# Routing tokens to two of eight experts: one sorted row per token in runs of four, fetched by an indirect gather

## The chip, the cores and the metric

One core of a Trainium2 chip runs the whole program. The metric is the device time in microseconds, from the program's first to its last instruction and a little around it. TensorE is PE in the profile, VectorE DVE, ScalarE ACT, GpSimd POOL, SyncE SP. SP and POOL also issue the transfers; an indirect transfer, whose rows are named by a list of numbers in SBUF, is issued by POOL alone.

## What is computed

Two blocks, both added to their input: a graph attention over 64 graphs of 128 nodes, then a mixture of experts over their 8192 tokens.

```python
h = input @ W;  e = leaky_relu(h @ (a1 + a2))          # per node
att = softmax(where(adj > 0, e, NEG));  out = elu(att @ h)
...
gate_logits = xf @ Wg + bg
top_w, top_i = top_k(gate_logits, 2);  top_w = softmax(top_w)
for e in range(8):
    h = gelu(xf @ W1[e] + b1[e])
    out += w_dense[:, e] * (h @ W2[e] + b2[e])
x = x + gnn(layernorm(x), adj);  x = x + ffn(layernorm(x))
```

D is 128, the hidden width H is 512, everything is float32.

## The kernel before, in words

The program has three stages, written out by hand for each engine; the engines meet at semaphores alone, and each engine takes its instructions in order.

**Front.** 16 batches of 4 graphs go through a software pipeline of 22 steps (`for t in range(STEPS)`): in step t batch t is loaded and its statistics are taken, batch t-1 is normalized, t-2 has its attention weights, t-3 its result, t-4 its second norm (into `pay`, the row that the experts will read, with two columns more, TOKEN and SECOND), and t-5 its gate logits. In the same steps ACT and POOL split the 8 experts' first weights into a high and a low part (`w_parts`: `w_high` by ACT, `w_low` by POOL, one expert a step from t = 2), and SP stores them to `w_dram`; SP waits for `w_low` before it loads the next expert's raw weights.

**Routing.** After every second batch (the last two: after each) DVE runs `choose` (the two best experts of each token by maxima, and a running count per expert, `upto`) and `place` (the row of each token in each expert's region of `rows_dram`). PE adds the counts over the partitions in between (`seated`). POOL then writes each token's row twice, once per expert, with one indirect scatter for each graph and expert (L374): 128 scatters of 128 rows. At the end DVE works out the expert and start of each quad of 512 rows, SP pads the regions' ends (L277) and waits until all rows are written.

**Quads.** 39 quads of 512 rows, each of one expert: SP loads `xg` (512 rows in one piece, L293) and the expert's weights; PE turns `xg` (`turn`, L840), ACT and DVE split it (`xT_hi`, `xT_lo`), PE does the first layer (`up`, L848 to L851), ACT the gelu, PE the second layer (`down`, L858), DVE adds the bias (`yT`), PE turns it back (`back_turn`, L864), DVE copies it (`y_sb`), POOL scatters it to `y_dram` in 4 indirect transfers (L382). `find_dest` on DVE finds their rows (`which`, `dest`). In turn i of PE's loop `back_turn(i-2)` and `turn(i+1)` stand between `up(i, 1)` and `down(i-1, 1)`.

**End.** Both results of each token are loaded, weighted and added to x.

Of the kernel before, what the change touches and what calls it, by code (L numbers as in the profile page):

```python
# [5 lines left out]
ALU = mybir.AluOpType  # L6
# [13 lines left out]
def gat_moe(nc, x, adj, W, a, Wg, bg, W1, b1, W2, b2, out):  # L20
# [24 lines left out]
    with ExitStack() as ctx:  # L45
# [6 lines left out]
        rows_dram = nc.dram_tensor("rows_dram", (E * REGION + SPARE * QUAD, ROW), F32, kind="Internal").ap()  # L52
        w_dram = nc.dram_tensor("w_dram", (E, P, 2, H), F32, kind="Internal").ap()
        y_dram = nc.dram_tensor("y_dram", (K * T + (E + E) * QUAD, D), F32, kind="Internal").ap()
        y_load = y_dram[0:K * T, :].rearrange("(k b g n) d -> b k n g d", k=K, g=G, n=N)
# [34 lines left out]

        WR = 2
        w_raw = sb("w_raw", [P, WR, H])
        w_parts = sb("w_parts", [P, WR, 2, H], F32R)
# [20 lines left out]
        SLOTS = 6  # L114
# [3 lines left out]
        MOST = 2 * G  # L118
# [5 lines left out]
        chosen = sb("chosen", [P, K, MOST, E])  # L124
        member = sb("member", [P, E, MOST + 1])
        upto = sb("upto", [P, E, MOST + 1])
        reset = sb("reset", [P, E, MOST + 1])
        seat = sb("seat", [P, MOST, E])
        picked = sb("picked", [P, K, MOST, E])
        row = sb("row", [P, K, MOST])  # L130
        row_i = sb("row_i", [P, K, B], I32)
        base_i = sb("base_i", [P, E], I32)
        base = sb("base", [P, E])
# [4 lines left out]

        pad_i = sb("pad_i", [P, E, TILES], I32)
        y_buf = sb("y_buf", [P, E * TILES * ROW])  # L140
        pad = y_buf[:].rearrange("p (e t c) -> p e t c", e=E, t=TILES)
        AHEAD = 4
        y_in = [y_buf[:, k * AHEAD * G * D:(k + 1) * AHEAD * G * D].rearrange("p (a g d) -> p a g d", a=AHEAD, g=G)
# [5 lines left out]
        quads = sb("quads", [P, 4, E])  # L149
        quads_i = sb("quads_i", [P, 2, E], I32)  # L150
        past = sb("past", [P, 2, E, NR])
        expert = sb("expert", [P, NR])
        expert_i = sb("expert_i", [P, NR], I32)
        start_f = sb("start_f", [P, NR])
        start_i = sb("start_i", [P, NR], I32)
        pad_row = sb("pad_row", [P, E], I32)

        LOADS = 3
# [18 lines left out]
        pad_step, spare_out, pad_made, pads_out = sem("pad_step"), sem("spare_out"), sem("pad_made"), sem("pads_out")  # L177
# [14 lines left out]
        route, scanned, seated, placed = sem("route"), sem("scanned"), sem("seated"), sem("placed")  # L192
        token_set = sem("token_set")
        sent = [sem(f"sent{i}") for i in range(SLOTS)]
        counts, experts_known = sem("counts"), sem("experts_known")
# [13 lines left out]


        GROUPS = [(j, j + 2) for j in range(0, NB - 2, 2)] + [(NB - 2, NB - 1), (NB - 1, NB)]
# [29 lines left out]
        def _(sp):  # L241
# [6 lines left out]
            for t in range(NB):  # L248
# [15 lines left out]
                if t == 2:  # L264
                    sp.wait_ge(pad_step, 3)
                    sp.dma_start(rows_dram[E * REGION:E * REGION + SPARE * QUAD, :].rearrange("(e p t) c -> p e (t c)", p=P, t=TILES),
                                 pad[:, 0:SPARE].rearrange("p e t c -> p e (t c)")).then_inc(spare_out, 16)


            sp.wait_ge(pad_made, 1)  # L270
            sp.wait_ge(experts_known, 1)
            regs = [sp.alloc_register(f"row_at{i}") for i in range(8)]
            of_expert = [sp.alloc_register(f"weights_of{i}") for i in range(4)]
            sp.load(regs[0:8], pad_row[0:1, 0:8])
            for e in range(E):
                at = sp.snap(regs[e], min_val=0, max_val=E * REGION - QUAD)
                sp.dma_start(rows_dram[bass.ds(at, QUAD), :].rearrange("(p t) c -> p (t c)", t=TILES),  # L277
                             pad[:, e].rearrange("p t c -> p (t c)")).then_inc(pads_out, 16)
            for s in range(SLOTS):
                sp.wait_ge(sent[s], 16 * K * G * used(s))  # L280
            sp.wait_ge(pads_out, 16 * E)
            sp.wait_ge(spare_out, 16)
            for r in range(WR):
                sp.wait_ge(w_out[r], 16 * E // WR)
            for i in range(NQ):
                if i % 4 == 0:
                    sp.load(regs[i % 8:i % 8 + 4], start_i[0:1, i:i + 4])
                    sp.load(of_expert[0:4], expert_i[0:1, i:i + 4])
                s = i % LOADS
                wait(sp, gT_done, i - LOADS + 1)  # L290
                wait(sp, dest_made, i - LOADS + 1)
                at = sp.snap(regs[i % 8], min_val=0, max_val=E * REGION + (SPARE - 1) * QUAD)
                sp.dma_start(xg[:, s].rearrange("p t c -> p (t c)"),  # L293
                             rows_dram[bass.ds(at, QUAD), :].rearrange("(p t) c -> p (t c)", t=TILES)).then_inc(xg_in[s], 16)
# [11 lines left out]
            def fetch(j):  # L306
                for k in range(K):
                    sp.dma_start(y_in[k][:, j % AHEAD], y_load[j, k]).then_inc(y_rows_in[k][j % AHEAD], 16)  # L308
# [12 lines left out]
        def _(pool):  # L321
# [6 lines left out]
            pool.memset(reset[:], 1.0)  # L328
            pool.memset(member[:], 0.0)
            pool.iota(rev_i[:], pattern=[[-1, E]], base=E, channel_multiplier=0)  # L330
            pool.iota(base_i[:], pattern=[[REGION, E]], base=0, channel_multiplier=0)
            pool.iota(token_i[:], pattern=[[P, B]], base=0, channel_multiplier=1)
            pool.iota(quad_i[:], pattern=[[1, NR]], base=0, channel_multiplier=0)
            pool.iota(pad_i[:], pattern=[[QUAD, E], [1, TILES]], base=K * T, channel_multiplier=TILES)
# [4 lines left out]
            pool.memset(reset[:, :, 0:1], 0.0)  # L339
            for dst, src in ((rev[:], rev_i[:]), (base[:], base_i[:]), (token[:], token_i[:]), (quad[:], quad_i[:])):  # L340
                last = pool.tensor_copy(dst, src)
            last.then_inc(tables_made, 1)
            pool.memset(y_buf[:], 0.0).then_inc(pad_step, 1)
            pool.wait_ge(pad_step, 1)
            pool.memset(pad[:, :, :, SECOND:SECOND + 1].rearrange("p e t c -> p e (t c)"), -1.0)
            pool.tensor_copy(pad[:, :, :, TOKEN], pad_i[:]).then_inc(pad_step, 1)
            pool.wait_ge(pad_step, 2)
            pool.tensor_copy(pad_i[:], pad[:, :, :, TOKEN]).then_inc(pad_step, 1)
            pool.wait_ge(tables_made, 1)

            for t in range(STEPS):
# [5 lines left out]
                if t == 3:  # L357
                    pool.wait_ge(spare_out, 16)
                    pool.tensor_scalar(pad[:, :, :, TOKEN], pad[:, :, :, TOKEN], float(E * QUAD), None, ALU.add
                                       ).then_inc(pad_made, 1)  # L360
                if 0 <= t - 4 < NB:
                    j = t - 4
                    wait(pool, sent[j % SLOTS], 16 * K * G * (j // SLOTS))
                    pool.tensor_copy(pay[:, j % SLOTS, :, TOKEN], token[:, j * G:(j + 1) * G]).then_inc(token_set, 1)
                n = group_ending(t - 5)
                if n is not None:
                    start, end = GROUPS[n]
                    pool.wait_ge(placed, n + 1)
# [133 lines left out]
        def _(dve):  # L502
# [64 lines left out]
            for t in range(STEPS):  # L567
# [124 lines left out]
                if n is not None:  # L692
                    dve.wait_ge(logit_copied, j5 + 1)
                    choose(n)
                    place(n)
# [206 lines left out]
```

## Time and profile before

| | |
|---|---|
| runs | 584.42 us median of 3 (584.24 to 585.73) |
| profiled execution | 584.07 us; span 582.3 us |
| PE busy | 396.8 us (68%) |
| POOL busy | 318.3 us (55%) |
| DVE busy | 293.6 us (50%) |
| ACT busy | 265.2 us (46%) |
| chain that ended last | PE 53%, POOL 12%, DVE 12%, issue 7%, ACT 7% |

Busy shares are means over stages that differ. The page's slices show PE at one to seven tenths in the first 220 us, idle around 230 us, then full until 526 us; so each stage has to be read by itself.

### The profile page before, as it was taken

Reading aid. Unit: us, or ns where it says so; the run is one execution under the profiler, and the core shown is the slowest. Engines: PE = TensorE matmul, PEld = TensorE weight load, DVE = VectorE, ACT = ScalarE, POOL = GpSimd, SP = SyncE. Lnnn points to the kernel's source line nnn. Section 1 sums busy time; section 2 is a strip of 40 time slices with the busy share of each in tenths; the row PEclk is TensorE's granted clock in tenths of the full one; section 3 lists DMA queues with packets and bytes.
Section 4 is the critical chain, followed back from the end, with each engine's and each line's share of the span. In section 5 each row is a group of like instructions: output and inputs, shape, how many; then the busy total and the mean of one; then the engine's idle time right before and its main releaser. Section 6 shows DMA issues by size and latency. Waiting matters only on the chain.

```text
span 582.3 us, 7412 instructions
## 1 busy us (share of the span) xinstructions
PE 396.8 (68%) x1710; PEld 286.7 (49%) x1710; DVE 293.6 (50%) x1136; ACT 265.2 (46%) x568; POOL 318.3 (55%) x351
## 2 busy tenths in 40 slices
PE   1476465565574220099999999999999999993000
PEld 1465465465474220066666666666666666661000
DVE  3588888898887533023333333333333333321795
ACT  3467565474574100054444444444444444440553
POOL 4011477777777777403555555555555555566454
PEclk9968785686777555579999999999999999998555
DMA  7554326341111114465655666665666655511997
GB/s 228 169 173 163 105 73 204 100 142 47 52 50 47 50 50 157 139 210 168 183 190 189 188 186 194 177 194 185 184 191 194 186 188 182 182 60 50 290 340 235
DMA packets 88346, 91.65 MB, mean 157 GB/s; under 512 B 8712, under 2 KB 69808, under 8 KB 88304
## 3 DMA queue, kind: packets, MB, share of 16 engines
q1 hardware_dynamic: 79216, 72.42, 41.3%
q0 software_dynamic: 9088, 18.76, 9.3%
q8 instruction: 15, 0.25, 0.2%
q14 instruction: 27, 0.22, 0.2%
HBM read 60.02 MB, written 31.13 MB: 157 GB/s over the span
## 4 chain that ended last, share of the span: by engine, by line
PE 53%; POOL 12%; DVE 12%; issue 7%; ACT 7%; SPq 4%; DMA 4%; POOLq 0%; ACTq 0%; DVEq 0%
PE bank L858 22%; POOL rows_dram L374 11%; PE bank L848 6%; PE bank L850 6%; PE bank L851 6%; ACT xn L424 3%; PE bank L840 3%; PE bank L864 3%; SPq L308 3%; PE bank L802 2%; DMA y_buf<-y_dram 2%; PE bank L788 2%; SPq L316 1%; POOL y_dram L382 1%; PE bank L795 1%
## 5 line engine op out<-in xcount | busy, mean ns | idle before, releaser
L382 POOL DMA_INDIRECT y_dram<-y_sb,dest x156 | 151.2, 969 | 144.4 <-DVE y_sb L753 105.8
L487 ACT ACTIVATE act_h<-bank,b_cols 128x512 f32<-128x512 f32 x156 | 107.1, 687 | 139.5 <-PE bank L851 139.0
L858 PE MATMUL bank<-act_h,w_now 128*128 128x512 f32 x312 | 158.8, 592 | 0.0
L374 POOL DMA_INDIRECT rows_dram<-pay,row_i x128 | 126.7, 990 | 46.1 <-issue 36.5
L848 PE MATMUL bank<-xT_hi,w_now 128*128 128x512 f32 x156 | 123.9, 794 | 0.7 <-ACT xT_hi L477 0.7
L724 DVE TENSOR_TENSOR xT_lo<-bank,xT_hi 128x512 fp32r<-128x512 f32 x39 | 27.0, 692 | 114.2 <-ACT xT_hi L477 114.2
L745 DVE TENSOR_SCALAR yT<-bank,b_cols 128x512 f32<-128x512 f32 x39 | 29.3, 751 | 73.3 <-PE bank L858 73.3
L850 PE MATMUL bank<-xT_lo,w_now 128*128 128x512 f32 x156 | 62.7, 402 | 0.0
L851 PE MATMUL bank<-xT_hi,w_now 128*128 128x512 f32 x156 | 62.0, 398 | 0.0
L858 PEld LDWEIGHTS bank<-act_h,w_now 128*128 128x128 f32 x312 | 55.8, 189 | 11.6 <-issue 1.4
L788 PE MATMUL bank<-ident,xn 128*128 128x128 f32 x64 | 15.5, 387 | 51.0 <-ACT xn L424 51.0
L848 PEld LDWEIGHTS bank<-xT_hi,w_now 128*128 128x128 f32 x156 | 30.1, 193 | 37.6 <-issue 36.0
L850 PEld LDWEIGHTS bank<-xT_lo,w_now 128*128 128x128 f32 x156 | 30.1, 193 | 36.8 <-issue 36.1
L840 PE MATMUL bank<-ident,xg 128*128 128x128 f32 x156 | 24.4, 281 | 24.9 <-DMA xg<-rows_dram 24.9
L757 DVE SCALAR_TENSOR_TENSOR x_all<-y_buf,gate,x_all 128x128 f32<-128x128 f32 x64 | 32.6, 573 | 13.3 <-DMA y_buf<-y_dram 12.9
L477 ACT ACTIVATE xT_hi<-bank 128x512 fp32r<-128x512 f32 x39 | 23.3, 597 | 29.6 <-PE bank L840 26.4
L355 POOL TENSOR_TENSOR w_parts<-w_raw,w_parts 128x512 fp32r<-128x512 f32 x8 | 10.2, 1269 | 47.4 <-ACT w_parts L463 47.4
L788 PEld LDWEIGHTS bank<-ident,xn 128*128 128x128 f32 x64 | 9.9, 192 | 53.0 <-ACT xn L424 53.0
L497 ACT ACTIVATE y_buf<-y_buf,gate 128x128 f32<-128x128 f32 x64 | 20.4, 390 | 32.0 <-DMA y_buf<-y_dram 32.0
L424 ACT ACTIVATE xn<-x_all,back,rstd 128x128 f32<-128x128 f32 x64 | 26.3, 481 | 15.7 <-DVE back L635 15.7
L851 PEld LDWEIGHTS bank<-xT_hi,w_now 128*128 128x128 f32 x156 | 29.8, 191 | 7.4
L802 PE MATMUL bank<-w_gat_s,xnT 128*128 128x129 f32 x128 | 31.2, 420 | 1.7 <-ACT xnT L436 1.7
(133 smaller groups left out, 621.0 us busy)
## 6 DMA issues: line engine op xcount, KB each, us to landing
w_now<-w_dram SPq DMA_DIRECT2D x39, 512.0 KB, 4.8
xg<-rows_dram SPq DMA_DIRECT2D x39, 260.0 KB, 3.5
w_now<-in_L_ffn_W_dram SPq DMA_DIRECT2D x39, 256.0 KB, 2.7
y_buf<-y_dram SPq DMA_DIRECT2D x32, 256.0 KB, 4.6
x_all<-in_x_dram SPq DMA_DIRECT2D x16, 256.0 KB, 4.4
adj_ring<-in_adj_dram SPq DMA_DIRECT2D x16, 256.0 KB, 3.7
w_dram<-w_parts SPq DMA_DIRECT2D x8, 512.0 KB, 3.9
out_dram<-x_all SPq DMA_DIRECT2D x16, 256.0 KB, 4.6
```

The source lines that it names most:

```text
L374: pool.indirect_dma_start(rows_dram, bass.IndirectOffsetOnAxis(ap=row_i[:, k, j * G + g:j * G + g + 1], axis=0), pay[:, j % SLOTS, g, :], ...
L382: pool.indirect_dma_start(y_dram, bass.IndirectOffsetOnAxis(ap=dest[:, i % DESTS, t:t + 1], axis=0), y_sb[:, i % YS, t, :], None).then_inc ...
L424: last = act.activation(xn[:, j % 2, g, :], x_all[:, j * G + g, :], ACT.Identity, bias=back[:, j % 2, 0, g:g + 1], scale=rstd[:, j % 2, 0, ...
L487: act.activation(act_h[:, i % 2, c], bank[1 + c][:], ACT.Gelu, bias=column(b1_cols, which_expert, c)).then_inc(gelu_done, 1)
L757: last = dve.scalar_tensor_tensor(x_all[:, j * G + g, :], y_in[0][:, j % AHEAD, g, :], gate[:, 0, j * G + g:j * G + g + 1], x_all[:, j * G ...
L788: last = pe.transpose(bank[0][:, g * N:(g + 1) * N], xn[:, j % 2, g, :], ident[:])
L802: last = pe.matmul(bank[3 + g // 2][:, g % 2 * (D + 1):(g % 2 + 1) * (D + 1)], xnT[:, g, :], w_gat_s[:], start=True, stop=True)
L840: last = pe.transpose(bank[0][:, t * P:(t + 1) * P], xg[:, q % LOADS, t, 0:D], ident[:])
L848: pe.matmul(bank[1 + c][:], w_high_c, xT_hi[:, q % 2], start=True, stop=False)
L850: pe.matmul(bank[1 + c][:], w_high_c, xT_lo[:, q % 2], start=False, stop=False)
L851: pe.matmul(bank[1 + c][:], w_low_c, xT_hi[:, q % 2], start=False, stop=True).then_inc(pre_done, 1)
L858: pe.matmul(acc, w2_now[:, q % WS, c * P:(c + 1) * P], act_h[:, q % 2, c], start=c == 0, stop=c == C - 1).then_inc(out_done, 1)
```

## The change

Each token is written once. Its row lies among the tokens of the same *pair* of experts (28 pairs) of the same group of batches, and each pair's rows begin at a multiple of four, so that a run of four rows belongs to one pair. The rank is taken per group of four batches (the last four batches: two groups of two), and `place` stands one step after `choose`. A quad is now a list of 128 runs of its expert, gathered by one indirect transfer on POOL from anywhere in `rows_dram`; both experts of a pair read the same runs. `rows_dram` is filled with blank rows by POOL first, in four stores. POOL copies each group's run counts and starts into `seg` (by expert, 14 small copies a group), and DVE finds, four quads at a time, which run each place of a quad holds (`find_runs`): the first four ahead of the quads, the others in every second turn of its loop. There are 41 quads. The scatter of y goes to two regions with places for blank rows.

```diff
-    NQ = K * T // QUAD + E - 1
+    PAIRS = E * (E - 1) // 2
+    GROUPS = [(0, 4), (4, 8), (8, 12), (12, 14), (14, 16)]
+    GROUP_ROWS = [(end - start) * G * N + PAIRS * (RUN - 1) for start, end in GROUPS]
+    SORTED = sum(GROUP_ROWS)
+    NQ = (K * SORTED + E * (QUAD - RUN)) // QUAD
...
-        SLOTS = 6
+        SLOTS = 8
-        LOADS = 3
+        LOADS = 5
...
-                sp.dma_start(xg[:, s].rearrange("p t c -> p (t c)"),
-                             rows_dram[bass.ds(at, QUAD), :].rearrange("(p t) c -> p (t c)", t=TILES)).then_inc(xg_in[s], 16)
...
+            pool.memset(blank[:], 0.0)
...
+            for n in range(BLANKS):
+                pool.wait_ge(blank_step, n + 2)
+                pool.dma_start(blanks[n], blank.rearrange("p t c -> p (t c)")).then_inc(blank_out, 16)
+                pool.wait_ge(blank_out, 16 * n + 16)
...
-                n = group_ending(t - 5)
+                n = group_ending(t - 6)
...
+                    pool.wait_ge(runs_made, n + 1)
+                    for h in range(1, E):
+                        b = h * (h - 1) // 2
+                        pool.tensor_copy(seg[:, h, n * E:n * E + h, :], runs[:, n % 2, b:b + h, :])
+                        last = pool.tensor_copy(seg[:, 0:h, n * E + h, :], runs[:, n % 2, b:b + h, :])
+                    last.then_inc(pairs_spread, 1)
...
+            def gather(q):
+                s = q % LOADS
+                pool.wait_ge(runs_known, q // MANY + 1)
+                wait(pool, gT_done, q - LOADS + 1)
+                wait(pool, dest_made, q - LOADS + 1)
+                pool.indirect_dma_start(xg[:, s].rearrange("p t c -> p (t c)"), None, run_rows,
+                                        bass.IndirectOffsetOnAxis(ap=run_i[:, q:q + 1], axis=0)).then_inc(xg_in[s], 16)
+            for q in range(LOADS):
+                gather(q)
             for i in range(NQ):
+                if i >= 1 and i + LOADS - 1 < NQ:
+                    gather(i + LOADS - 1)
                 pool.wait_ge(dest_made, i + 1)
                 pool.wait_ge(y_copied, i + 1)
...
+                link(dve.tensor_tensor(member[:, :, 1:m + 1], code[:, 0:m].unsqueeze(1).to_broadcast([P, PAIRS, m]),
+                                       codes[:].unsqueeze(2).to_broadcast([P, PAIRS, m]), ALU.is_equal))
+                size = PAIRS * (m + 1)
+                dve.tensor_tensor_scan(upto_s[:, 0:size], reset_s[:, 0 if m == MOST else 1, 0:size], member_s[:, 0:size], 0.0,
+                                       ALU.mult, ALU.add).then_inc(scanned, 1)
...
+                link(dve.tensor_tensor(picked[0], seats, offset[:].unsqueeze(2).to_broadcast([P, PAIRS, m]), ALU.add))
+                link(dve.tensor_tensor(picked[1], picked[0], per_pair(member_s, m)[:, :, 1:m + 1], ALU.mult))
+                link(dve.tensor_reduce(row[:, 0:m], picked[1].rearrange("p b g -> p g b"), AX.X, ALU.add))
...
+            def find_runs(n):
+                some_quads = slice(*PIECES[n])
+                many = PIECES[n][1] - PIECES[n][0]
+                shape = [P, many, last]
+                link(dve.tensor_tensor(past[:, 0:many], place_f[:, some_quads].unsqueeze(2).to_broadcast(shape),
+                                       seg_end[:, 0:last].unsqueeze(1).to_broadcast(shape), ALU.is_ge))
+                link(dve.tensor_tensor(past[:, 0:many], past[:, 0:many],
+                                       seg_step[:, 0:last].unsqueeze(1).to_broadcast(shape), ALU.mult))
+                link(dve.tensor_reduce(run_f[:, some_quads], past[:, 0:many], AX.X, ALU.add))
...
                     find_dest(i + 1)
+                if i % 2 == 0 and i // 2 + 1 < len(PIECES):
+                    find_runs(i // 2 + 1)
                 if q >= 0:
```

Three places in the order of the instructions follow; a row is the line, the operation, the tile written and read, its size, and the semaphores it waits for. First POOL's start. Before, the splitting of the weights (`w_parts`, here L355) follows the blank tables at once:

```order
L343 MEMSET y_buf 128x4160
L345 MEMSET y_buf 128x32 [waits pad_step]
L346 CAST y_buf<-pad_i 128x32
L348 CAST pad_i<-y_buf 128x32 [waits pad_step]
L355 TENSOR_TENSOR w_parts<-w_raw,w_parts 128x512 [waits w_high,tables_made]
```

After, where `blank` lies in `act_h` and the weights' parts in `y_buf`:

```order
L353 MEMSET act_h 128x3510
L354 IOTA blank_i 128x27
L356 MEMSET act_h 128x27 [waits blank_step]
L357 CAST act_h<-blank_i 128x27
L361 DMA rows_dram<-act_h 128x3510 [waits blank_step]
L364 TENSOR_SCALAR act_h<-act_h 128x27 [waits blank_out]
...
L366 MEMSET always 128x328 [waits blank_out]
...
L380 TENSOR_TENSOR y_buf<-y_buf 128x512 [waits w_high] x3
```

Four stores and their waits now stand ahead of the first `w_low` in POOL's queue. Second, DVE's loop over the quads, one turn (the third or so); before:

```order
L724 TENSOR_TENSOR xT_lo<-bank,xT_hi 128x512 [waits pre_done,gT_high]
L729 TENSOR_SCALAR which<-xg,expert 128x4 [waits xg_in1]
L733 TENSOR_TENSOR dest<-which,xg 128x4 [waits dest_step]
L753 COPY y_sb<-bank 128x512 [waits scattered0,y_done]
L745 ISA [waits y_done,out_done]
L745 TENSOR_SCALAR yT<-bank,b_cols 128x512
```

After, in an even turn:

```order
L794 TENSOR_TENSOR xT_lo<-bank,xT_hi 128x512 [waits pre_done,gT_high]
L799 TENSOR_SCALAR which<-xg,expert 128x4 [waits xg_in4]
L803 TENSOR_TENSOR dest<-which,xg 128x4 [waits scattered1,dest_step]
L774 TENSOR_TENSOR past<-place_f,seg_end 128x1308
L776 TENSOR_TENSOR past<-past,seg_step 128x1308 [waits route]
L778 TENSOR_REDUCE run_f<-past 128x4 [waits route]
L779 SCALAR_TENSOR_TENSOR run_i<-run_f,seg_shift,place_f 128x4 [waits route]
L825 COPY y_sb<-bank 128x512 [waits scattered2,y_done]
L815 ISA [waits y_done,out_done]
L815 TENSOR_SCALAR yT<-bank,b_cols 128x512
```

The four operations of `find_runs` have come between `dest` and the copy `y_sb`, ahead of the next `yT`. Third, the end of POOL's scatter and its first quads; before:

```order
L374 DMA rows_dram<-pay,row_i 73216x130 [waits token_set,normed2,placed]
L374 DMA rows_dram<-pay,row_i 73216x130 x7
L382 DMA y_dram<-y_sb,dest 24576x128 [waits y_copied,dest_made]
L382 DMA y_dram<-y_sb,dest 24576x128 x3
L382 DMA y_dram<-y_sb,dest 24576x128 [waits y_copied,dest_made]
```

After:

```order
L401 DMA rows_dram<-pay,row_i 13824x130 [waits token_set,normed2,placed]
L401 DMA rows_dram<-pay,row_i 13824x130 x7
L413 DMA xg<-rows_dram,run_i 128x520 [waits sent5,sent4,sent6,sent3,sent7,sent2,runs_known,sent1,sent0]
L413 DMA xg<-rows_dram,run_i 128x520 [waits runs_known] x4
L424 DMA y_dram<-y_sb,dest 44032x128 [waits y_copied,dest_made]
L424 DMA y_dram<-y_sb,dest 44032x128 x3
L413 DMA xg<-rows_dram,run_i 128x520 [waits dest_made,gT_done,runs_known]
L424 DMA y_dram<-y_sb,dest 44032x128 [waits y_copied,dest_made]
```

The load of `xg` has moved from SP's queue to POOL's: five ahead, and from then on one behind the four scatters of each quad.

## Rows read from the trace of the kernel before

**Rows 1.** Page, costliest groups; chain that ended last (start, length); POOL's timeline.
```profile
L374 POOL DMA_INDIRECT rows_dram<-pay,row_i x128 | 126.7, 990 | 46.1 <-issue 36.5
...
240.28 2.29 DMA rows_dram<-pay,row_i
243.56 2.76 DMA xg<-rows_dram
...
199.35 0.33 POOL L364 COPY pay<-token 128x4 f32<-128x4 f32 x2
```

**Rows 2.** Windows: stage, length, busy PE PEld DVE ACT POOL, PEclk, DMA share, GB/s.
```profile
164.00:241.00 77.00, 23.22 (x124) 21.23 (x122) 37.46 (x193) 17.98 (x49) 58.70 (x64) 0.59 0.24 79
253.00:526.00 273.00, 272.91 (x1069) 176.15 (x1069) 89.16 (x190) 128.26 (x192) 143.25 (x148) 1.00 0.57 176
530.00:533.00 3.00, 0.00 (x0) 0.00 (x0) 0.45 (x1) 0.00 (x0) 2.39 (x3) 1.00 0.14 45
541.00:582.00 41.00, 0.00 (x0) 0.00 (x0) 32.65 (x64) 20.44 (x64) 20.50 (x16) 0.50 1.04 297
```

**Rows 3.** Timeline of one turn of the quad loop: start, length, engine, line.
```profile
344.22 0.69 DVE L753 COPY y_sb<-bank 128x512 f32<-128x512 f32 x1
...
345.67 0.97 POOL L382 DMA_INDIRECT y_dram<-y_sb,dest  x1 [2.32 <-DVE y_sb L753]
...
346.74 0.75 DVE L745 TENSOR_SCALAR yT<-bank,b_cols 128x512 f32<-128x512 f32 x1 [1.83 <-PE bank L858]
...
348.69 0.60 PE L864 MATMUL bank<-ident,yT 128*128 128x128 f32 x4
...
349.12 0.60 PE L840 MATMUL bank<-ident,xg 128*128 128x128 f32 x4
...
349.49 0.97 POOL L382 DMA_INDIRECT y_dram<-y_sb,dest  x1 [0.30 <-issue]
...
355.80 0.60 PE L864 MATMUL bank<-ident,yT 128*128 128x128 f32 x4
```

**Rows 4.** Timelines of POOL, SP and ACT, 0 to 45 us.
```profile
3.61 3.56 POOL L343 MEMSET y_buf<- 128x4160 f32 x1
...
26.18 1.26 POOL L355 TENSOR_TENSOR w_parts<-w_raw,w_parts 128x512 fp32r<-128x512 f32 x1 [18.35 <-ACT w_parts L463]
...
27.86 0.43 SPq L260 DMA_DIRECT2D w_dram<-w_parts  x1
...
43.09 0.63 ACT L463 ACTIVATE w_parts<-w_raw 128x512 fp32r<-128x512 f32 x1
```

**Rows 5.** DMA issues: tile, queue, count, KB each, median us to landing.
```profile
xg<-rows_dram SPq DMA_DIRECT2D x39, 260.0 KB, 3.5
...
w_dram<-w_parts SPq DMA_DIRECT2D x8, 512.0 KB, 3.9
...
y_dram<-y_sb,dest POOLq DMA_INDIRECT x156, 3.7
...
rows_dram<-y_buf SPq DMA_DIRECT2D x1, 1820.0 KB, 8.6
```

**Rows 6.** Timeline of DVE in step 6; its groups by line, shapes apart.
```profile
51.32 0.29 DVE L580 BATCH_NORM_STATS2 stats<-x_all 128x6 f32<-128x128 f32 x1
...
59.95 0.22 DVE L529 TENSOR_REDUCE first<-logits 128x8 f32<-128x64 f32 x1
...
L532 DVE TENSOR_REDUCE key<-work 128x8 f32<-128x64 f32 x14 | 3.1, 220 | 0.5
...
L544 DVE TENSOR_TENSOR_SCAN upto<-reset,member 128x72 f32<-128x72 f32 x7 | 2.2, 308 | 0.2
...
L706 DVE TENSOR_TENSOR past<-quad,quads 128x320 f32<-128x320 f32 x1 | 0.5, 492 | 0.0
...
L710 DVE TENSOR_REDUCE start_f<-past 128x40 f32<-128x320 f32 x1 | 0.8, 768 | 0.0
...
L673 DVE TENSOR_REDUCE edges<-mask 128x4 f32<-128x512 f32 x16 | 10.8, 677 | 0.1
```

More of the change, by code:

```diff
@@ L39, in gat_moe @@
     assert N == P and D == P and NB % 2 == 0 and H % P == 0 and E * C + E <= P
+    assert GROUPS[-1][1] == NB and all(rows % RUN == 0 for rows in GROUP_ROWS)
     x_dram = x.rearrange("(b g) n d -> b n g d", g=G)
@@ new lines, in _ @@
+            pool.memset(always[:], 1.0)
+            pool.iota(quad_i[:], pattern=[[1, NR]], base=0, channel_multiplier=0)
+            pool.iota(place_i[:], pattern=[[P, NR]], base=0, channel_multiplier=1)
+            pool.memset(seg[:, :, 0:SEGS - 1, :].rearrange("p e s k -> p e (s k)"), 0.0)
+            pool.memset(seg[:, :, SEGS - 1:SEGS, 1:2].rearrange("p e s k -> p (e s k)"), float(SORTED // RUN)).then_inc(made, 1)
+            pool.wait_ge(made, 3)
+            for dst, src in ((quad[:], quad_i[:]), (place_f[:], place_i[:])):
+                last = pool.tensor_copy(dst, src)
@@ L351, in _ @@
+            last.then_inc(tables_made, 1)
             for t in range(STEPS):
@@ L522, in over_experts @@
                     return ap.unsqueeze(2).to_broadcast([P, m, E])
[L524 to L526 removed]
+                member = per_pair(member_s, m)
                 source = logits[:, graphs]
@@ L658, in _ @@
                                       b_gate[:].unsqueeze(1).to_broadcast([P, G, E]), ALU.add).then_inc(logit_copied, 1)
+                n = group_ending(j5 - 1)
+                if n is not None:
+                    place(n)
                 if has(3):
@@ new lines, in _ @@
+            link(dve.tensor_tensor(past_expert[:], quad[:].unsqueeze(2).to_broadcast([P, NR, E - 1]),
+                                   quads[:, 2, 0:E - 1].unsqueeze(1).to_broadcast([P, NR, E - 1]), ALU.is_ge))
+            link(dve.tensor_reduce(expert[:], past_expert[:], AX.X, ALU.add))
+            dve.tensor_copy(expert_i[:], expert[:]).then_inc(experts_known, 1)
+            last = E * SEGS - 1
+            link(dve.tensor_tensor_scan(seg_end[:], always[:], seg_len, 0.0, ALU.mult, ALU.add))
@@ L713, in _ @@
+            find_runs(0)
             dve.wait_ge(experts_known, 1)
@@ L826, in _ @@
                     wait(pe, placed, n)
[L827 to L832 removed]
+                    pe.matmul(bank[7][:, 0:PAIRS * m], lower[:], per_pair(member_s, m)[:, :, 1:m + 1], start=True, stop=False)
+                    pe.matmul(bank[7][:, 0:PAIRS * m], ones[:], per_pair(upto_s, m)[:, :, 0:m], start=False, stop=True)
+                    pe.matmul(bank[7][:, PAIRS * m:PAIRS * m + PAIRS], ones[:], per_pair(upto_s, m)[:, :, m], start=True, stop=True
+                              ).then_inc(seated, 1)
             pe.wait_ge(experts_known, 1)
```

234 lines of the change are left out of this document (114 added, 120 removed).

## The prediction

> **What bounds the kernel now.** I read the stages first (one row of the view by windows for each), then what POOL does in the first long stage, then one turn of the quad loop. Until 241 us POOL sets the end: it issues 128 scatters at 0.990 us with 36.5 us of gaps between them, 1.275 us each or 163 us in all [rows 1], while in 164 to 241 PE is busy 23.2 of 77 us and DVE 37.5 [rows 2]. The last scatter starts at 240.28 and lands 2.29 later; the load of the first quad, issued at 243.56, lands at 246.32 [rows 1], and PE starts on it. From 253 to 526 PE sets the pace: 272.91 us busy out of 273.00, at a granted clock of 1.00 [rows 2]. One quad takes 7.11 us, from one turning back of y at 348.69 to the next at 355.80 [rows 3]; 39 quads. The last 41 us move data at 297 GB/s [rows 2]; nothing in them changes. The profiled execution took 584.07 us, span 582.3 and 1.8 around it; the median of the three runs is 584.42, 0.35 more. I sum against 584.07. About 0.3% (1.7 us) is what a measurement of this kernel can tell from no change.
>
> **Fill of the blank rows (new, POOL, at the start).** Four stores of 128 x 3510 numbers (1797 KB), each waited for, then 0.5 us of marking. POOL's setup ahead of them ends at 3.61 now and has a memset of 4160 numbers in 3.56, 0.86 ns each [rows 4]. The larger tables (1284 more numbers, 1.1 us), some short iotas (0.4) and the blank memset (3510 numbers, 3.0) with its short steps (0.9) put the first store at 9.0. The nearest row is the 1820 KB store from SP: 8.6 us to landing [rows 5], with the first loads beside it. So 9.1 a piece: the fourth lands at 45.0, short setup until 46.9, and only then the first w_low (1.26) [rows 4] at 48.2. Before, that was done by 27.4 and SP's store of the weights followed at 27.86 [rows 4]. This store takes 3.9 [rows 5]; so it lands at 52.5. ACT's third copy of weights waits for it and ran at 43.09 before [rows 4]: ACT, which stands in order, stops 9.4 us there, and every engine behind it. Bounds: 1797 KB at 297 GB/s is 6.05, which takes 10.2 us off and leaves no stop; 8.6 with a whole issue of 0.97 ahead of it makes the stop 13.3. I take 8.6, as that row is the same store in the same stretch.
>
> The Trainium skill ("DMA: Bandwidth & Descriptors", "Anatomy of one DMA — SWDGE (gpsimd) path") gives a transfer from this queue 2.0 us and its bytes at 436 GB/s: an estimate of 6.1 us for a piece. By it the stop is gone and the sum is 9.4 lower; the row of 8.6 is against it, and no row here shows a plain store from POOL.
>
> **Router on DVE.** Short operations cost 0.152 us + 1.06 ns a number (64 numbers 0.220, 320 numbers 0.492), a strided reduction 1.93 ns (320 in 0.768), a scan 2.2 ns (72 in 0.308) [rows 6], and 0.03 between two. choose for 16 graphs: ten operations of 128 numbers 3.2, four short ones 0.5, member (448) 0.66, scan (476) 1.2: 5.6 us. place: six short ones 1.2, two of 448 1.3, the strided reduction 1.0, three short ones 0.4: 3.9. That is 9.5 per four batches. The wait for PE's seats goes, as place stands a step later; PE's product of 448 columns lies beside the first 3.5 us of DVE's next step, and without that cover each of the five groups would wait for it once. A step without routing takes 8.63 (51.32 to 59.95) [rows 6]. Step 16 then starts at 51.32 + 10 x 8.63 + 2 x 9.5 + 9.4 = 166.0. Steps from there bring no new batch; I take 7.5 for them. With choose (5.6), the part of step 17 ahead of place (3.5) and place (3.9), the third group is placed at 186.5.
>
> **Scatter: 64 in place of 128.** From here POOL is the chain: 0.3, 16 scatters (20.4), 14 small copies at half of 0.33 [rows 1] (2.3), 8 scatters (10.2), copies (2.3), 8 scatters (10.2): 232.2. DVE's tables after the last copies (221.9) need some 10 us by the same rates, so they end just ahead of POOL. The last scatter lands at 233.2, the gather follows at 233.4, and with 3.7 to landing (an indirect transfer amid the quads [rows 5]) PE starts at 237.1: **9.2 us sooner**. Weights no longer wait for the scatter; that lies beside it. With the fill's bounds it is 5.3 to 18.6 sooner.
>
> **Two quads more.** NQ is (2 x 8612 + 8 x 508) // 512 = 41, not 39: **14.2 us** at 7.11.
>
> **The search for runs in DVE's loop.** In every second turn four operations stand between dest and the copy y_sb. Two of 1308 numbers take 1.54 each, the reduction 1.49 (512 numbers in 0.677 [rows 6]), the last 0.2: 4.8 us with the gaps. Counted from a turning back B (341.58, one period ahead of 348.69): y_sb starts at B + 2.64, now 7.48; it takes 0.69 and yT 0.75 [rows 3], so yT ends at 8.9. PE needs it for the next turning back at 7.11: **1.8 us of stall**. No cover is left, since yT had just 1.2 us to spare (346.74 + 0.75 against 348.69 [rows 3]).
>
> **The gather in POOL's queue.** It stands behind the four scatters of the quad before. POOL starts 1.45 us after y_sb does and needs 5.09 for four (345.67 to 349.49 and one more issue [rows 3]). After a search: y_sb at 7.48, scatters from 8.93, gather(I+3) at 14.02, landed at 17.7. PE turns that quad two turns later, 0.43 into it: 14.22 + 1.8 + 0.43 = 16.45. So **1.3 us** more. Without a search the gather lands at 12.9 against 14.65: hidden, with 1.8 to spare. The landing's bounds are 2.3 (the last scatter, with little beside it [rows 1]) and 3.7; SP's load takes 3.5 [rows 5]. I take 3.7, the indirect row beside the same weight traffic. Turns 2 to 16 have 8 whole searches: 8 x 3.07 = **24.6 us** (14.4 without the late gather). The gaps do not cost clock: PE had nothing to do in 530 to 533 and the granted clock stayed 1.00 [rows 2].
>
> **Sum:** 584.07 - 9.2 + 14.2 + 24.6 = **613.7 us**.
>
> **Rivals.**
> (1) The gather lands within 2.4 us, as the last scatter does: 10.2 less, 603.5. For it: 2.29 in [rows 1]; against it, 3.5 and 3.7 in [rows 5].
> (2) The fill lands in 6 us: ACT does not stop, 604.3. For it, 297 GB/s at the end [rows 2]; against, the 8.6. This is also what the skill's figure would make of it.
> (3) The gather is dear on POOL, since each of its 128 pieces has four times the bytes. From 1.72 us of issue on (7.11 - 5.09 - 0.30) POOL sets the loop. At 1.94: 0.22 x 24 quads and 0.97 x 8 more, 627; by bytes 3.9, 9.3 a quad, some 690. Against it: both scatters have 128 pieces and cost 0.97 to 0.99 in [rows 1], so I hold to the count.
> (4) Not slower: the search hides in DVE's gaps. It decides from 1.8 us a search on down, where neither yT nor the gather is late; then the loop pays only 14.2 and the time is 589.1 at the fill I took, and no longer slower than before from a fill of 7.3 us a piece down (579.7 with none of the stop). For it: DVE idles more than half of each turn; against it, the 4.8 us from three rows, and their place ahead of y_sb.
>
> **How the numbers follow.** Main case 0.47 (its own range 606 to 620: the fill from 7.5 to 9.6, searches of 4.5 to 5.2); rival 1 0.15; rival 2 0.15; rival 3 0.12; rival 4 0.11, of which 0.05 faster, 0.03 the same, 0.03 slower. The range is 598 to 627: down to rivals 1 and 2 with a cheap rest, up to rival 3 with a doubled issue; outside stay rival 4 and the tail of rival 3. Faster 0.05, same 0.04, slower 0.91.
>
> **What would show it.** The fourth fill landing near 45 and ACT's third weight copy near 52; the first quad's data near 237; 41 quads; in every second turn up to the 16th a search of 4.8 us, PE waiting for yT 1.8 us and for xg 1.3; 7.11 per quad afterwards. I am wrong if the steps run on behind the fill, if POOL's gather takes more than 1.7 us, or if PE's waits in the early turns are missing.

## The result, and the profile after

The changed kernel takes 618.92 us (median of 4 runs, 618.53 to 621.17) against 585.08 (4 runs, 584.24 to 586.27): a ratio of 1.0585, 95% interval 1.0551 to 1.0618. It is slower, inside the forecast range of 598 to 627 and 5 us above the forecast of 613.7. The profiled execution took 619.13 with a span of 617.4, which is 35.1 us longer than the span before.

The windows of the changed kernel (columns as in [rows 2]) show where the quad loop is slower. The stretch up to 402 holds the searches, the next one does not.

```profile
233.00:402.00 169.00, 142.56 (x521) 88.89 (x522) 86.27 (x134) 64.92 (x97) 82.48 (x83) 0.95 0.43 138
402.00:565.00 163.00, 160.93 (x628) 102.82 (x627) 53.79 (x112) 72.99 (x109) 110.80 (x115) 1.00 0.54 171
```

Its chain of work that ended last, start and length, has the four stores of blank rows, the store of the weight parts that ACT waits for, the first quad's gather, and then gathers amid the loop. In [rows 1] the first quad landed at 246.32; here it lands at 229.88 + 3.44 = 233.32. The gathers that PE waits for in the loop land 3.45 to 6.48 us after their issue, where 3.7 was assumed.

```profile
8.92 9.42 DMA rows_dram<-act_h
19.09 7.11 DMA rows_dram<-act_h
26.93 5.95 DMA rows_dram<-act_h
33.60 6.22 DMA rows_dram<-act_h
43.22 3.79 DMA w_dram<-y_buf
...
229.88 3.44 DMA xg<-rows_dram,run_i
264.01 6.19 DMA xg<-rows_dram,run_i
284.26 3.45 DMA xg<-rows_dram,run_i
301.32 5.06 DMA xg<-rows_dram,run_i
337.35 6.48 DMA xg<-rows_dram,run_i
374.90 4.92 DMA xg<-rows_dram,run_i
```

The chain of waits of the changed kernel lists waiter, releaser, microseconds in all, times, longest. PE waits for the gathered quad 44.7 us, 28.3 of it once at the start, so 16.4 in eight turns of the loop. It waits for yT up to 1.8 us at a time, as forecast: 9.5 us in all, of which 0.9 stand ahead of the last turning back, in the kernel before too.

```profile
PE bank L910 <- DMA xg<-rows_dram,run_i: 44.7, 9, 28.3
PE bank L934 <- DVE yT L815: 9.5, 7, 1.8
ACT y_buf L505 <- DMA w_dram<-y_buf: 5.7, 1, 5.7
```

The costliest groups of the changed kernel, beside the scatter's row in [rows 1]: a gather costs POOL what a scatter does, in spite of four times the bytes, and the three long operations of a search, 1.51 to 1.52 us each where they are whole, make 4.55 of the 4.8 us that were forecast.

```profile
L401 POOL DMA_INDIRECT rows_dram<-pay,row_i x64 | 63.6, 994 | 20.0 <-issue 18.5 <-DVE pay L614 1.6
L413 POOL DMA_INDIRECT xg<-rows_dram,run_i x41 | 43.0, 1048 | 28.6 <-issue 11.9 <-DVE run_i L779 11.9 <-DMA rows_dram<-pay,row_i 4.8
...
L774 DVE TENSOR_TENSOR past<-place_f,seg_end 128x1308 f32<-128x1308 f32 (+1 forms) x11 | 15.7, 1429 | 0.0
```

The four parts of the 35.1 us, with the marks of the table further down: PE starts 13.0 us sooner; from there to the first turning back it takes 16.5 in place of 16.9; the loop from the first to the last turning back takes 313.3 in place of 265.7 (47.6 more); the rest of the span 54.1 in place of 53.2. A loop without a wait takes 279.9 us for 41 quads (40 turns of 7.11, less 4.5, as the last two turns take 5.53 and 4.18); for 39 quads the same sum gives the 265.7 of before. So of the 47.6, 14.2 are two quads and **33.4 are lost** in the early turns; the forecast had 24.6 for them. PE's waits there are 25.0 of the 33.4 (16.4 for gathers, 8.6 for yT); the other 8.4 is work that took longer, of which more below.

Two turns of the changed kernel's timeline tell why the gather is late by different amounts. At 264.01 POOL issues a gather, and 0.66 us later, before that issue has ended, SP issues the load of a quad's weights, 512 KB. At 284.26 SP is 1.09 us behind.

```profile
264.01 0.98 POOL L413 DMA_INDIRECT xg<-rows_dram,run_i  x1 [0.30 <-issue]
264.67 0.34 SPq L304 DMA_DIRECT2D w_now<-w_dram  x1
270.24 0.48 PE L910 MATMUL bank<-ident,xg 128*128 128x128 f32 x1 [3.64 <-DMA xg<-rows_dram,run_i]
...
284.26 0.98 POOL L413 DMA_INDIRECT xg<-rows_dram,run_i  x1 [0.31 <-issue]
285.35 0.35 SPq L304 DMA_DIRECT2D w_now<-w_dram  x1
287.76 0.44 PE L910 MATMUL bank<-ident,xg 128*128 128x128 f32 x2 [0.82 <-DMA xg<-rows_dram,run_i]
```

The first gather lands after 6.19 us and stops PE for 3.64, the second after 3.45 and stops it for 0.82. In this trace the four gathers with a weights' load 0.51 to 0.74 us behind them took 4.92 to 6.48; those with 1.07 to 1.14 took 3.45 to 3.85. The lag is not all of it: in e9, the same kernel again, one with 1.09 took 5.61 and one with 0.74 took 4.51. The second layer's weights (256 KB) are not what tells the two apart, as SP issues them within 0.14 us of either gather. That gave the theory for the experiments: a search costs through three things, the late yT, the gather that stands behind late scatters, and that gather's meeting with the weights' load. The rivals were that the late yT is the root and the gather only follows it, and that the gather is dear in POOL's queue wherever the search stands.

### The profile page after: what moved, and what is told of

Same layout as the page of the kernel before. It is cut to its first block, busy times and chain, and to the rows that moved or that the text cites. A ratio compares the mean times of both kernels' runs of the same rounds, so it can differ in the third digit from the quotient of the medians.

```text
span 617.4 us, 7489 instructions
## 1 busy us (share of the span) xinstructions
PE 423.7 (69%) x1758; PEld 297.2 (48%) x1758; DVE 342.8 (56%) x1135; ACT 271.5 (44%) x578; POOL 320.6 (52%) x423
## 3 DMA queue, kind: packets, MB, share of 16 engines
q0 software_dynamic: 11152, 33.13, 15.5%
## 4 chain that ended last, share of the span: by engine, by line
PE 35%; DVE 18%; DMA 16%; POOL 14%; issue 9%; ACT 6%; SPq 1%; POOLq 0%; ACTq 0%; DVEq 0%
PE bank L928 13%; POOL y_dram L424 6%; DMA xg<-rows_dram,run_i 5%; POOL rows_dram L401 5%; DMA rows_dram<-act_h 5%; PE bank L920 4%; PE bank L918 4%; PE bank L921 4%; DMA y_buf<-y_dram 3%; PE bank L910 3%; ACT xn L466 2%; DVE past L776 2%; DVE run_f L778 2%; DVE past L774 2%; PE bank L934 2%
## 5 line engine op out<-in xcount | busy, mean ns | idle before, releaser
L424 POOL DMA_INDIRECT y_dram<-y_sb,dest x164 | 157.6, 961 | 116.8 <-DVE y_sb L825 75.3
L529 ACT ACTIVATE act_h<-bank,b_cols 128x512 f32<-128x512 f32 x164 | 112.5, 687 | 151.1 <-PE bank L921 151.1
L928 PE MATMUL bank<-act_h,w_now 128*128 128x512 f32 x328 | 170.1, 602 | 0.0
L918 PE MATMUL bank<-xT_hi,w_now 128*128 128x512 f32 x164 | 132.1, 806 | 0.7 <-ACT xT_hi L519 0.7
L794 DVE TENSOR_TENSOR xT_lo<-bank,xT_hi 128x512 fp32r<-128x512 f32 x41 | 28.3, 691 | 126.3 <-ACT xT_hi L519 126.3
L401 POOL DMA_INDIRECT rows_dram<-pay,row_i x64 | 63.6, 994 | 20.0 <-issue 18.5
L920 PE MATMUL bank<-xT_lo,w_now 128*128 128x512 f32 x164 | 66.3, 404 | 0.2 <-DVE xT_lo L794 0.2
L921 PE MATMUL bank<-xT_hi,w_now 128*128 128x512 f32 x164 | 65.5, 400 | 0.0
L928 PEld LDWEIGHTS bank<-act_h,w_now 128*128 128x128 f32 x328 | 59.5, 192 | 12.4 <-issue 1.4
L413 POOL DMA_INDIRECT xg<-rows_dram,run_i x41 | 43.0, 1048 | 28.6 <-issue 11.9
L910 PE MATMUL bank<-ident,xg 128*128 128x128 f32 x164 | 26.5, 287 | 44.7 <-DMA xg<-rows_dram,run_i 44.7
L910 PEld LDWEIGHTS bank<-ident,xg 128*128 128x128 f32 x164 | 19.8, 147 | 47.3 <-issue 28.6
L380 POOL TENSOR_TENSOR y_buf<-y_buf 128x512 fp32r<-128x512 f32 x8 | 10.2, 1285 | 46.1 <-ACT y_buf L505 46.1
```

What stands on the lines that cost most here:

```text
L401: pool.indirect_dma_start(rows_dram, bass.IndirectOffsetOnAxis(ap=row_i[:, j * G + g:j * G + g + 1], axis=0), pay[:, j % SLOTS, g, :], Non ...
L413: pool.indirect_dma_start(xg[:, s].rearrange("p t c -> p (t c)"), None, run_rows, bass.IndirectOffsetOnAxis(ap=run_i[:, q:q + 1], axis=0)) ...
L424: pool.indirect_dma_start(y_dram, bass.IndirectOffsetOnAxis(ap=dest[:, i % DESTS, t:t + 1], axis=0), y_sb[:, i % YS, t, :], None).then_inc ...
L529: act.activation(act_h[:, i % 2, c], bank[1 + c][:], ACT.Gelu, bias=column(b1_cols, which_expert, c)).then_inc(gelu_done, 1)
L910: last = pe.transpose(bank[0][:, t * P:(t + 1) * P], xg[:, q % LOADS, t, 0:D], ident[:])
L918: pe.matmul(bank[1 + c][:], w_high_c, xT_hi[:, q % 2], start=True, stop=False)
```

## The experiments

All are edits of the changed kernel. The table has, in microseconds: PE's start on the first quad, the first and the last turning back of y, what the loop takes above a loop without a wait (column waits; slower work is in it), the span behind the last turning back, and the median of the timed runs. All but the median are of the profiled execution.

```
kernel                     start   first    last  waits  behind  median
before                    246.46  263.37  529.07    0.0    53.2  585.1
changed                   233.46  249.99  563.31   33.4    54.1  618.9
e1_search_before          235.29  286.83  566.89    0.2    55.9  621.3
e2_search_after_y         232.98  249.51  544.88   15.5    52.1  601.1
e3_loads7                 233.47  250.00  545.21   15.3    55.4  604.2
e4_no_w1_loads            233.81  250.34  555.34   25.1    55.6  611.2
e5_halves_after_y         234.76  251.27  532.63    1.5    57.0  587.9
e6_fill_in_steps          227.76  244.29  560.15   36.0    54.6  615.8
e7_39_quads               235.73  252.50  550.40   32.2    59.2  610.0
e8_halves_and_steps       229.49  246.01  527.36    1.5    53.6  582.9
e9_changed_again          233.63  250.17  563.32   33.3    54.5  619.5
e10_best_39               228.58  245.12  512.28    1.5    57.3  574.2
e11_weights_behind_gather 234.72  251.47  557.47   26.1    54.7  611.5
e12_best_40               227.79  244.32  518.60    1.5    59.5  580.5
```

**All searches ahead of the loop (e1).**

```diff
-            find_runs(0)
+            for n in range(len(PIECES)):
+                find_runs(n)
...
-                if i % 2 == 0 and i // 2 + 1 < len(PIECES):
-                    find_runs(i // 2 + 1)
```

> All eleven searches stand ahead of the quad loop, none is in it. Theory (the search's place in DVE's loop costs 33 us, through yT and through the gather behind the scatters): nine whole searches at 4.83 us and one short one come ahead of the first quad, about 45 us, and the loop loses its 33, so about 631 us, and in the loop one quad takes 7.11 us from the first turning back of y to the last, with PE waiting for neither yT nor xg. Rival (the gather in POOL's queue is what holds the loop, five issues a quad where there were four): the early turns stay above 8 us a quad and the time is 645 to 665 us.

The loop did what the theory said: 7.11 us in every turn, and 33.2 us of waits gone. Windows of this kernel:

```profile
280.00:400.00 120.00, 120.00 (x472) 77.34 (x471) 39.33 (x84) 56.72 (x85) 74.52 (x77) 1.00 0.56 176
400.00:540.00 140.00, 140.00 (x555) 90.86 (x554) 46.25 (x99) 65.66 (x99) 94.83 (x99) 1.00 0.61 187
```

PE is busy without a gap, though POOL issues a gather in every turn: the rival of a dear gather falls. The total missed, 621.3 for 631, as DVE began the searches at 225.5, while PE was still waiting for its first quad, and the first turning back came 36.8 us later, not 45.

**Search behind y_sb (e2), deeper buffers (e3).** In e2 the two lines of the search move behind the copy y_sb. In e3 they stay:

```diff
-        LOADS = 5
+        LOADS = 7
...
                 pool.wait_ge(y_copied, i + 1)
+                if i >= 2:
+                    pool.wait_ge(scattered[(i - 2) % YS], 16 * TILES * ((i - 2) // YS + 1))
```

> The search is moved behind the copy y_sb, so that scatters and gather are released on time, and only the next yT stands behind it. Theory: PE's waits for xg (16.4 us over the early turns) go, its waits for yT (1.6 us in each searched pair of turns, 12 to 14 us in all with what follows them) stay: 598 to 603 us. Rival A (late yT is the root, and the late gather only follows from it): little changes, 612 to 619. Rival B (the gather is late because its transfer meets the weights' load, wherever the search stands): PE goes on waiting for xg, 608 to 615.

> Seven buffers for quads in place of five, so that each gather is issued two turns earlier; POOL waits for the scatters of the quad before last, which have landed by then. The search stays where it is. Theory: PE's waits for xg vanish, those for yT stay: 598 to 603 us, the same as with the search behind y_sb, by the opposite means. Rival A (late yT is the root): 612 to 619. Rival (the gather is dear in itself): no gain, as POOL has as many issues as before, 615 to 620.

The chain of waits of e2, then that of e3 (its line 936 is the turning back of y, 912 the turn of a quad):

```profile
PE bank L910 <- DMA xg<-rows_dram,run_i: 28.4, 1, 28.4
PE bank L934 <- DVE yT L815: 14.5, 9, 1.7
```

```profile
PE bank L912 <- DMA xg<-rows_dram,run_i: 28.5, 1, 28.5
PE bank L936 <- DVE yT L817: 14.5, 9, 1.8
```

In both, PE waits for a gather only at the start, and the waits for yT stay. The two loops agree within 0.2 us by opposite means, so both rivals for the late gather fall: it is neither a follower of the late yT nor dear in itself. 15.5 us are the price of yT alone, 1.94 in each of eight pairs of turns. The median of e3 is 1 us above its range and 3 above that of e2; its profile has that time behind the loop, 1.5 us of it in POOL's closing DRAIN (6.12 in place of 4.66 us; more on it at e10).

**The weights' load and the gather (e4, e11).** e4 leaves out 38 of the 41 loads of the first layer's weights, so most quads are multiplied with the wrong ones. e11 keeps all loads and adds one wait on SP:

```diff
                 wait(sp, pre_done, (i - WS + 1) * C)
+                if i >= WS:
+                    sp.wait_ge(xg_in[(i - 1) % LOADS], (i - 1) // LOADS * 16 + 16)
```

> The first layer's weights are loaded for the first three quads alone and used for all quads, so this kernel leaves out 38 of 41 loads of 512 KB. Theory (a gather that is issued within 0.75 us of such a load lands in 4.9 to 6.5 us instead of 3.4): no gather in the loop lands later than 3.8 us, PE's waits for xg fall from 16.4 to 7 or so, and the time is 608 to 612. Rival (the landing is long because the scatters stand beside it, or by itself): landings of 5 to 6.5 us stay, 617 to 620.

> The load of the first layer's weights for quad i waits until the gather for quad i - 1 has landed; all loads are made, the search stays ahead of y_sb. Theory (a weights' load issued within 0.75 us of a gather gets ahead of it): no gather of the early turns takes 5 us or more to land, PE's waits for xg fall to some 8 to 10 us, and the time is 610 to 613, as in the kernel without these loads. Rival (it was the missing traffic as a whole, not the order of the two, that made those gathers land sooner): 616 to 620, with landings of 5 to 6.5 us still there.

Chain of e11 (gathers), and windows of e11 over its searched turns:

```profile
265.48 3.74 DMA xg<-rows_dram,run_i
...
335.37 3.75 DMA xg<-rows_dram,run_i
...
370.29 3.70 DMA xg<-rows_dram,run_i
```

```profile
264.00:400.00 136.00, 115.28 (x444) 71.92 (x443) 70.58 (x109) 52.84 (x79) 84.82 (x80) 1.00 0.50 152
```

The gathers that PE waits for land within 3.88 us, and its waits in the loop come to 9.3 us in place of 16.4 (e4: 8.6). Both times are inside their ranges, 611.2 and 611.5. As e11 moves every byte, it is when the two transfers run, and not how much is moved. The load of the second layer's weights stays within 0.2 us of these gathers in both kernels, so it is not the cause. The sharper number of e4's theory missed: the median landing in its searched turns is 3.9, the longest 4.7 (4.8 in e11). The landings above 4.3 us are of gathers whose issue held POOL for up to 2.2 us (last section); PE waited for none of them.

The collision costs more than its waits, as the windows of the changed kernel around the stop at 266.6 show:

```profile
266.60:270.20 3.60, 0.00 (x1) 0.00 (x0) 0.00 (x0) 0.39 (x1) 2.83 (x3) 0.96 0.66 247
270.20:273.20 3.00, 2.96 (x7) 1.93 (x8) 1.14 (x4) 0.60 (x1) 0.98 (x1) 0.50 0.39 115
273.20:277.00 3.80, 3.80 (x14) 2.41 (x13) 3.73 (x3) 1.37 (x2) 0.00 (x0) 0.98 0.00 1
```

After 3.6 us with nothing to do, PE worked for 3.0 us at a granted clock of 0.50, that is 1.2 GHz, and went on at the full 2.4. The clock fell so twice more, behind the stops of 2.44 and 4.11 us; behind one of 2.30 us, at 379.87, it stayed at 1.00.

```profile
307.60:310.80 3.20, 3.20 (x7) 1.67 (x5) 2.98 (x5) 0.80 (x2) 0.98 (x1) 0.50 0.40 106
345.10:348.40 3.30, 3.30 (x7) 1.67 (x5) 3.13 (x5) 0.75 (x2) 0.00 (x0) 0.50 0.26 81
```

Half the speed in these three stretches (3.0, 3.2 and 3.3 us) costs some 5 us, an estimate. In e11, where no wait for a gather is longer than 1.33 us, the clock is 1.00 throughout. Its chain of waits:

```profile
PE bank L912 <- DMA xg<-rows_dram,run_i: 37.4, 9, 28.1
PE bank L936 <- DVE yT L817: 14.0, 9, 1.7
```

So e11's loop is 7.3 us shorter, and not by its waits alone: PE waits 7.1 us less for gathers and 4.5 more for yT (14.0 in place of 9.5; in the changed kernel the next yT was at most 0.56 us late behind the three longest stops). That is 2.6 net. The other 4.7 agrees with the estimate for the clock; no run changed the clock by itself.

**Short search behind y_sb (e5).** Pieces of two quads, one a turn:

```diff
-        MANY = 4
+        MANY = 2
...
+            find_runs(1)
...
                     dve.tensor_copy(flat(y_sb[:, q % YS]), bank[7][:]).then_inc(y_copied, 1)
+                if i + 2 < len(PIECES):
+                    find_runs(i + 2)
```

> The search is cut into pieces of two quads in place of four (2.4 us in place of 4.8), one in every turn, behind the copy y_sb. Theory: y_sb ends 3.3 us into a turn, a short search 5.8 us, yT 6.6 us, before the 7.11 us at which PE wants it, so no wait in the loop is left and the 15.5 us that the long search behind y_sb still cost (8 pairs of turns of 16.16 us in place of 14.22) go: 584 to 588 us, 7.1 to 7.2 us in every turn. Rival (a search costs by its four links, not by its elements, or any work on DVE there makes yT late): 592 to 601 us.

587.88 us (12 runs, 586.3 to 591.33), ratio 1.0041, 1.0020 to 1.0062: 0.4% slower than the kernel before. Of the 33.4 us 1.5 are left: turns of 7.33 and 7.20 beside ones of 7.11. DVE does the same search as in the changed kernel; only its place and its length differ.

**Fill in steps (e6).**

```diff
-            for n in range(BLANKS):
+            def fill(n):
...
-                pool.wait_ge(blank_out, 16 * n + 16)
...
+            fill(0)
...
+                if 1 <= t - 1 < BLANKS:
+                    fill(t - 1)
...
+                    pool.wait_ge(blank_out, 16 * BLANKS)
```

> The four stores of blank rows are spread: the first ahead of the steps, the other three in POOL's steps 2 to 4, behind the first weight parts; nothing else is changed. Theory (the fill stops ACT, and with it all engines, for 5.7 us, as POOL stands in the fill when the weight parts are due): 5 to 6 us less than the changed kernel, 613 to 614. Rival (the stop is the transfer's traffic against the first loads, which stays wherever the fill is issued): 617 to 620.

ACT's third weight copy in the changed kernel, then in e6: it starts at 42.80 in place of 47.03, without a wait, and POOL's part follows at once.

```profile
47.03 0.63 ACT L505 ACTIVATE y_buf<-y_buf 128x512 fp32r<-128x512 f32 x1 [5.75 <-DMA w_dram<-y_buf]
```

```profile
42.80 0.63 ACT L509 ACTIVATE y_buf<-y_buf 128x512 fp32r<-128x512 f32 x1
43.52 1.26 POOL L381 TENSOR_TENSOR y_buf<-y_buf 128x512 fp32r<-128x512 f32 x1 [5.33 <-ACT y_buf L509]
```

PE's start comes 5.7 us sooner, as the theory had it. The median gained 3.1 (615.8), between the two ranges: in the profiled execution the loop loses 36.0 in place of 33.4, as PE waits 18.6 us for gathers in place of 16.4 (five of those beside a weights' load landed after 4.8 to 6.7 us) and the clock fell four times in place of three. Where the loop has no wait left, the same edit gives 5.0 (e5 to e8, below).

**Both (e8).** The edits of e5 and e6 together.

> Both: the short search behind y_sb in every turn, and the fill spread over the steps. Theory: the two gains add, 33 and 5.7 us less than the changed kernel, 579 to 582, which would be faster than the kernel before by 0.5 to 1%. Rival (the loop's end is set by POOL's queue once PE no longer waits, or the start by traffic): 585 to 590.

582.89 us (12 runs, 580.82 to 586.2), ratio 0.9955, 0.9934 to 0.9977: 0.45% faster than the kernel before, a small gain but clear of the noise, and 1 us above its range. The windows of e8 over the searched turns and the rest of the loop:

```profile
246.00:374.00 128.00, 127.79 (x501) 81.51 (x500) 86.83 (x158) 59.55 (x89) 83.75 (x87) 1.00 0.59 180
374.00:527.00 153.00, 152.32 (x594) 97.37 (x592) 49.85 (x105) 69.65 (x104) 103.24 (x108) 1.00 0.56 171
```

**Fewer quads (e7, e10, e12), and the changed kernel again (e9).** The number of quads is lowered by two or one; the rows of this input fit, those of another need not.

```diff
-    NQ = (K * SORTED + E * (QUAD - RUN)) // QUAD
+    NQ = (K * SORTED + E * (QUAD - RUN)) // QUAD - 2
```

> The loop runs over 39 quads in place of 41; tables and blank rows are sized as for 41. (This input needs no more than 39; another could.) Theory (a quad more costs a whole turn of PE): 14.2 us less than the changed kernel, 604 to 605.5. Rival (the two last quads hold no rows and cost less, or the end gives part of it back, since the scatters are POOL's): 608 to 619.

> The changed kernel once more, unaltered, as the yardstick for the kernel with 39 quads beside it. 618 to 621 us on both theories; the stretch from the last turning back of y to the end, which was 54.1 us in its first profile and 52.1 to 59.2 us in eight others of kernels that share it, shows how far that stretch differs between two executions of one kernel.

> The kernel with the short search behind y_sb and the fill in steps, over 39 quads in place of 41 (tables and blank rows sized as for 41). No wait in its loop is left, so that the price of two quads is read alone. Theory (two whole turns of PE, 14.2 us; the 9 us that 39 quads gave the changed kernel fell short because its front and its last stretch happened to be longer): 568 to 570 us against its 582.9. Rival (the last stretch gives some 5 us back whenever there are fewer quads): 573 to 576.

> The kernel with the short search behind y_sb and the fill in steps, over 40 quads. With 39 the loop was 14.2 us shorter, but 5.3 us with no engine and no transfer at work stood behind the last store's landing, where there are 0.6 or less with 41. Theory (a quad costs 7.1 us in the loop, and the empty stretch belongs to 39 alone): 575 to 577. Rival (the empty stretch stands in every kernel of fewer than 41): 580 to 582.

In the loop a quad costs what was said: from e8 to e10 14.2 us (281.4 to 267.2), from e8 to e12 7.1. The medians fell by less, 610.0 for e7 where 604 to 605.5 was expected, and 574.2 (ratio 0.9836, 0.9817 to 0.9854) and 580.5 (0.9934, 0.9908 to 0.9961) for e10 and e12, as the rival had it. What is missing lies behind the last addition. In e10 the last store has landed at 563.0 us and the other engines have come to their end by 563.3, but POOL's closing instruction, a DRAIN, lasts until 569.4. Here it is in e10, then in e9 (its duration in ns as minimum, median and maximum of one, then its start):

```profile
L56 POOLq DRAIN  x1: 9972/9972/9972, 559.4 to 559.4; - x1
```

```profile
L56 POOLq DRAIN  x1: 4653/4653/4653, 612.9 to 612.9; - x1
```

It takes 9.96 to 10.37 us in the three kernels of 39 or 40 quads, 4.65 or 4.66 in the changed kernel and all others of 41 but e3 (6.12), and 5.64 in the kernel before. So e10 gives 5.3 us back there, and its median is 5.5 short of 14.2. Why the DRAIN takes longer stays open: the kernel before has 39 quads too, so it is not their number alone. It is no part of the change's price. The changed kernel itself, run again (e9), took 619.5 us, as expected.

## Why the prediction was right, and where it was off

**Direction and place: right.** Slower, by the search in DVE's loop and two quads, against a shorter front. The range held, and so did the main case's own (606 to 620), though the fill lay just outside its condition: four pieces of 7.2 us on average, where it has 7.5 to 9.6.

**Front: the mechanism right, the fill over-sized.** The term was 9.4 us of stop for ACT; the stop is 5.7, and without the fill in its way (e6) it is gone. Four pieces were put at 9.1 each, so that the last would land at 45.0; POOL is free of them at 39.8 (33.60 + 6.22). Only the first landed like [rows 5]'s 8.6 us (9.42); the others took 7.11, 5.95 and 6.22. The Trainium skill ("DMA: Bandwidth & Descriptors", "Anatomy of one DMA — SWDGE (gpsimd) path") gives an estimate of 6.1 us for such a piece; the last two pieces agree with it, the first two do not. In e6, where the three later pieces run amid the loads of the steps, they took 8.57 to 8.79, like the row that the forecast went by; what moves beside a piece was not varied by itself. The rest of the front's sum is borne out as a total: without the stop it gave a start at 237.1 - 9.4 = 227.7, and e6 starts at 227.76. So the front gave 13.0 us, not 9.2.

**Two quads: right,** 14.2 us in the loop (e10).

**Search, late yT: right.** Forecast 8 x 1.8 = 14.4; measured 15.5 (e2, e3).

**Search, late gather: the cause right, its bounds wrong.** Forecast 8 x 1.3 = 10.4 with a landing of 3.7 us, and 3.7 as the upper bound. Where the weights' load keeps off, the loop loses 26.1 us (e11), 10.6 above what yT costs alone: the forecast. The step that failed is "the landing's bounds are 2.3 and 3.7": a gather issued just ahead of a weights' load took 4.9 to 6.5. With the clock that falls behind such stops, that is worth 7.3 to 8.3 us (33.4 less e11's 26.1 or e4's 25.1). The median landings of [rows 5] could not show it: before, SP issued the loads of quads and of weights one after another in one queue.

**"The gaps do not cost clock": wrong for long gaps.** The row it rested on [rows 2] ends at 533, inside the gap; in the next microseconds of the same trace the granted clock is 0.50:

```profile
534.00:537.00 3.00, 0.00 (x0) 0.00 (x0) 0.00 (x0) 0.00 (x0) 2.30 (x3) 0.50 0.13 44
```

So the row showed a clock that had not fallen yet. In the changed kernel it was 0.50 for some 3 us behind the stops of 2.44, 3.64 and 4.11 us. By the estimate above that is some 5 of the 7.3.

The sum with the measured sizes, 584.07 - 13.0 + 14.2 + 33.4 = 618.7, is 0.4 below the profiled 619.13. The errors of the fill (3.7 too much cost) and of the landing and the clock (some 8 too little) partly cancelled. That is luck: the forecast was nearer than its terms.

**Rivals.** Gather within 2.4 us: fell (3.4 is the median). Fill in 6 us: half true, two pieces of four. Gather dear on POOL: fell, 1.05 us each. Search hidden: not here, but e5 and e8 show that it was a matter of the place; rival 4 put the point of decision at 1.8 us where the search then stood, and behind y_sb 2.4 us fit.

## What to carry to other kernels

Work in the gaps of an engine that is more than half idle is hidden only if the next thing due behind it, here y_sb and yT, still has its slack: cut the work to the smallest slack, and put it behind the result that others wait for first. For a transfer with a deadline, a median landing is no bound: look at what other queue issues within the same microsecond, and let the bulk load wait for the urgent one. When two terms of a forecast are bounded by one row each, say what happens if both are wrong the same way; here they were wrong in opposite ways.

## What was not expected of the hardware

Four gathers of the changed kernel held POOL for 1.12 to 2.17 us in place of 0.98. Its timeline at the first of them:

```profile
290.02 1.52 DVE L774 TENSOR_TENSOR past<-place_f,seg_end 128x1308 f32<-128x1308 f32 x1
290.61 1.78 POOL L413 DMA_INDIRECT xg<-rows_dram,run_i  x1 [0.30 <-issue]
291.57 1.52 DVE L776 TENSOR_TENSOR past<-past,seg_step 128x1308 f32<-128x1308 f32 x1
```

Each began while DVE was in the search's first operation, whose two inputs both lie in SBUF, and ended 0.84 or 0.85 us after that operation did, however much of it was left: here 292.39 against 291.54. The same holds for three gathers of e9 and eight of e11 (0.85 or 0.86). Gathers that began during xT_lo, yT or y_sb, which read a bank, took 0.98, a dozen and more in every kernel. It does not hang on the gather: in e2 eight scatters began in the search's first operation and eight in its second, both with two inputs in SBUF; they took 1.23 to 1.52 us and ended 0.83 to 0.87 after the operation. Eight that began in the reduction, which has one input, took 0.96. The Trainium skill ("SBUF — State Buffer", "Who interferes with whom") says that a DVE operation with two inputs in SBUF keeps out a GpSimd instruction that reads SBUF, and one with at most one such input outside the two-port modes does not; these rows agree, if an indirect issue's reading of its row numbers counts, which no run here shows apart. The same section of the Trainium skill tells of a probe in which tensor_tensor did not stall a DMA; for these indirect ones the rows above show that it does. It cost next to nothing here, as those gathers were early.
